# A shorter head, out_b by a matmul row, and the last batches' x loaded beside the last tiles

## The edit

- Head, statistics: the chunks of 20 and 16 tiles become one of 36. VectorE norms batches 0 and 7 (`BY_VECTOR`) and makes the low parts of the mixer's weights, which GpSimd made; four tiles of the last chunk are read before `place_all(0)` in place of twelve.
- Head, TensorE: it starts with 30 products on a tile of ones and has 2 and 3 more between the first batches; it no longer waits for the parameters before the first transpose, and `count(0)` stands behind `turn(3)`.
- `out_b`: GpSimd added it to each batch in the loop. Now GpSimd prepares two rows (a high and a low part, repeated four times) once, and `out_product` begins with a product of 512 columns that adds them in PSUM.
- End: `out_product` and `s_out` of the last batch stand behind the last tile. x of batches 12 to 15 goes to buffers of its own and is loaded earlier, and their results are stored from the y buffer. GpSimd adds x of batches 10 and 11 after the last scatters, and their stores are issued behind the y loads of the tail.

```diff
-        CHUNKS = ((0, 12), (12, 16), (28, 20), (48, 16))
+        CHUNKS = ((0, 12), (12, 16), (28, 36))
+
+        BY_VECTOR = (0, B0[2])
...
         def x_back(b):
 
             if b >= FIN_IN:
-                return by_row(y01[:, (b % SLOTS) * BATCH_ROWS:(b % SLOTS) * BATCH_ROWS + T])
+                return by_row((z[:, :], acc_of(B - 2, 0), vpad[:, 0, PAD:], vpad[:, 1, PAD:])
+                              [b - FIN_IN])
             return y_rows(b)[:, :, 1, :]
...
                 sp.dma_start(half(out_v[b:b + 1].rearrange("a p j d -> (a p) j d"), h),
-                             half(x_back(b), h)).then_inc(s_out[b % SLOTS], 16)
+                             half(y_rows(b), h)[:, :, 0, :]).then_inc(s_out[b % SLOTS], 16)
...
-                else:
-                    sp.wait_ge(s_out[b % SLOTS], 16 * (b // SLOTS))
+                elif b == FIN_IN:
+                    sp.wait_ge(s_zt, B)
+                elif b == FIN_IN + 1:
+                    sp.wait_ge(s_gv, 2 * (B - 2) + 1)
+                elif b == FIN_IN + 2:
+                    sp.wait_ge(s_yl, 2 * B)
...
-            for i in range(TILES, at_step(FIN_IN - 1) + 13):
+            last_out = at_step(FIN_IN - 2) + 11
+            for i in range(TILES, last_out):
                 combine_before(i)
-            for b in range(FIN_IN, B):
-                x_in(b)
+                for b in range(FIN_IN, B):
+                    if i == last_out - (6 if b < FIN_IN + 2 else 1):
+                        x_in(b)
...
                 for h in range(2):
                     y_half_in(b, h)
+            for b in range(FIN_IN - 2, FIN_IN):
+                result_out(b)
...
                 step(nc.gpsimd.tensor_copy(w[:, 0], raw))
-                step(nc.gpsimd.tensor_tensor(out=w[:, 1], in0=raw, in1=w[:, 0].bitcast(F32),
-                                             op=ALU.subtract))
             assert step.n == WEIGHT_STEPS
+            bias = Linked(pool, s_bias)
...
+            bias(nc.gpsimd.tensor_copy(bias_rows[:, :, :], bias_lo.rearrange("p (a d) -> p a d", a=1)
+                                       .to_broadcast([P, S, D])))
...
-                if q % 2 == 1 and q // 2 < B:
-                    add_out_bias(q // 2)
                 scatter_y(q)
                 b = 2 * (q - FIN_QUAD)
-                if 0 <= b - 2 < FIN_IN:
+                if 0 <= b - 2 < FIN_IN - 2:
                     add_x(b - 2)
                     add_x(b - 1)
...
+            add_x(FIN_IN - 2)
+            add_x(FIN_IN - 1)
...
-            normalise(0)
-            turned(0, 2)
+            normalise(1)
+            keep_turned(0)
+            normalise(2)
+            keep_turned(1)
             keep_turned(2)
...
             statistics(0)
             scales(0)
+            normalise(0)
             statistics(1)
             scales(1)
-            read_tiles(CHUNKS[2][0], CHUNKS[2][0] + 12)
+
+            first, end = CHUNKS[2][0], CHUNKS[2][0] + CHUNKS[2][1]
             choose_all(0)
+            read_tiles(first, first + 4)
             place_all(0)
-            statistics(2, 12)
+            statistics(2, 4)
             scales(2)
+            normalise(B0[2])
             choose_all(1)
+            dve.wait_ge(s_mws, WEIGHT_STEPS)
+            for raw, w in SPLIT:
+                V.tensor_tensor(out=w[:, 1], in0=raw, in1=w[:, 0].bitcast(F32), op=ALU.subtract
+                                ).then_inc(s_mwl, 1)
             place_all(1)
-            statistics(3)
-            scales(3)
...
-                elif n == 31 and is_batch(b):
+                elif n == 31 and is_batch(b) and not is_last(b):
                     s_out(b)
...
             experts_schedule(dve.Fori, expert_step)
+            s_out(B - 1)
...
+            def keep_busy(n):
+
+                for _ in range(n):
+                    mm(banks[MA][:, :], chl[:, 0, 0, 0:P], chl[:, 0, 0, :], start=True, stop=True)
+
+            pe.wait_ge(s_warm, 1)
+            keep_busy(30)
             pe.wait_ge(s_const, 2)
-            pe.wait_ge(s_params, 16 * 9)
...
             turn(0)
-            logits_of(0, B0[1] - 1)
-            route_logits(B0[1] - 1)
-            turn(B0[1])
-            logits_of(B0[1], B0[1] + 1)
+            keep_busy(2)
+            turn(1)
+            route_logits(0)
+            keep_busy(3)
+            turn(2)
+            route_logits(1)
+            route_logits(2)
+            turn(3)
             count(0)
+            logits_of(3, 5)
             bias_product()
...
+                mm(banks[MC][:, :], first_two[:, :],
+                   bias_rows[:, :, :].rearrange("p j d -> p (j d)"), start=True, stop=False)
                 for j in range(S):
                     for c in range(CB):
                         last = mm(banks[MC][:, j * D:(j + 1) * D],
                                   gated[:, c, j * P:(j + 1) * P], outw[:, c, :],
-                                  start=(c == 0), stop=(c == CB - 1))
+                                  start=False, stop=(j == S - 1 and c == CB - 1))
...
-                elif n == 13 and is_batch(b):
+                elif n == 13 and is_batch(b) and not is_last(b):
                     out_product(b)
...
             experts_schedule(pe.Fori, expert_step)
 
+            out_product(B - 1)
```

More of the change, by code:

```diff
@@ L109, in recurrent_moe_block @@
             .rearrange("p (j c) -> p j c", c=REC)
-        out_bias = sb("out_bias", [P, D])
+        bias_rows = sb("bias_rows", [P, S, D], F32R)
+        first_two = sb("first_two", [P, P], F32R)
         ident = sb("ident", [P, P])
@@ L154, in recurrent_moe_block @@
         inw_scaled = z[:, :]
+        out_bias, bias_lo = (acc[:, 2 * T + n * D:2 * T + (n + 1) * D] for n in (2, 3))
         xn_t = [vpad[:, 0, 0:T], vpad[:, 1, 0:T]]
@@ L212, in recurrent_moe_block @@
         s_params = sem("params_loaded")
+        s_rw = sem("router_weights_loaded")
         s_mixraw = sem("mixer_weights_loaded")
@@ L215, in recurrent_moe_block @@
         s_const = sem("constants_built")
+        s_warm = sem("ones_for_tensor_engine")
         s_tri = sem("triangle_built")
@@ L228, in recurrent_moe_block @@
         s_xn = sem("batches_normed")
+        s_xnv = sem("batches_normed_by_vector")
         s_xt = sem("xn_transposed")
@@ L245, in recurrent_moe_block @@
         s_mws = sem("mixer_weight_steps")
+        s_mwl = sem("mixer_weights_lo")
         s_bmm = sem("bias_product")
@@ L281, in recurrent_moe_block @@
         s_gv = sem("gated_sum")
-        s_bias = sem("out_bias_added")
+        s_bias = sem("bias_rows_steps")
         s_o = sem("out_product")
@@ L292, in recurrent_moe_block @@
                                                 "result_ready"))
+        s_xl = [sem(f"last_x_loaded_{n}") for n in range(B - FIN_IN)]
         s_out = [sem(f"result_stored_{n}") for n in range(SLOTS)]
@@ L316, in wait @@
                     self.engine.wait_ge(self.counter, self.n)
-        WEIGHT_STEPS = 6
+        WEIGHT_STEPS, BIAS_STEPS = 4, 7
+        SPLIT = ((inw_scaled, inw[:, :, :]),
+                 (mixw_raw, mixw[:, :, :, :].rearrange("p l c n -> p l (c n)")))
         def experts_schedule(fori, step):
@@ L356, in rows_by, with wait_normed, is_last @@
             return n
+        def wait_normed(engine, n):
+            by_vector = len([b for b in BY_VECTOR if b < n])
+            engine.wait_ge(s_xnv, by_vector)
+            if n > by_vector:
+                engine.wait_ge(s_xn, n - by_vector)
         def is_batch(b):
             return not isinstance(b, int) or 0 <= b < B
+        def is_last(b):
+            return isinstance(b, int) and b == B - 1
         def past(b, n=1):
@@ L381, in x_back, with x_loaded @@
             if b >= FIN_IN:
-                return by_row(y01[:, (b % SLOTS) * BATCH_ROWS:(b % SLOTS) * BATCH_ROWS + T])
+                return by_row((z[:, :], acc_of(B - 2, 0), vpad[:, 0, PAD:], vpad[:, 1, PAD:])
+                              [b - FIN_IN])
             return y_rows(b)[:, :, 1, :]
+        def x_loaded(b):
+            return s_xb[b % SLOTS] if b < FIN_IN else s_xl[b - FIN_IN]
         def half(v, h):
@@ L417, in _ @@
                 load_x(n)
-            for dst, src in ((route_w[:, :], w_route),
-                             (gamma_c, gamma.rearrange("(p a) -> p a", a=1)),
+            sp.dma_start(route_w[:, :], w_route).then_inc(s_rw, 16)
+            for dst, src in ((gamma_c, gamma.rearrange("(p a) -> p a", a=1)),
                              (beta_c, beta.rearrange("(p a) -> p a", a=1)),
@@ L426, in _ @@
                              (ld_c, log_decay.rearrange("(c p) -> p c", p=P)),
-                             (out_bias[:, :], out_b.rearrange("(a d) -> a d", a=1)
+                             (out_bias, out_b.rearrange("(a d) -> a d", a=1)
                               .to_broadcast([P, D]))):
@@ L485, in x_in @@
                     sp.wait_ge(s_f0[0], b + 1)
-                else:
-                    sp.wait_ge(s_out[b % SLOTS], 16 * (b // SLOTS))
```

(109 more changed lines are left out.)

## The computation

```python
xn = _layernorm(x)                        # (16, 512, 128)
# mixer
u = (layernorm(xn) * gamma + beta) @ in_w + in_b
g, v = split(u); g = sigmoid(g)
v = causal_dwconv(v, dw_w, dw_b) + (scan(v, sigmoid(log_decay)) @ mix_w + mix_b)
s = xn + (g * v @ out_w + out_b)
# experts: top 2 of 8 by xn @ Wr, weights by a softmax of the two logits
h = silu(xn @ Wg[e]) * (xn @ Wu[e]);  eo = h @ Wd[e] / sqrt(12)
x = x + s * silu(sum of the two weighted eo)
```

## The kernel as it stood

| before | us |
| --- | --- |
| median of 3 runs | 624.72 (624.54 to 625.43) |
| profiled execution, its own time | 625.36 |
| its span | 623.6 |
| TensorE busy | 566.3 (91%) |
| VectorE busy | 509.6 (82%) |
| ScalarE busy | 390.9 (63%) |
| GpSimd busy | 370.2 (59%) |
| first expert tile's transpose (L1623) starts | 69.96 |
| last scatter to `y_tok` (L635) starts | 603.08 |
| last addition of x (L1461) starts | 620.80 |

### Its profile

The page is one execution under the profiler, slowest core; times in us unless marked ns, Lnnn a source line. Parts: engine busy times, 40 slices in busy tenths (PEclk is TensorE's granted clock), DMA queues, the critical chain, the costliest instruction groups (busy, mean ns, idle before and its releaser), DMA issues.

```text
span 623.6 us, 13947 instructions
## 1 busy us (share of the span) xinstructions
PE 566.3 (91%) x3477; PEld 490.3 (79%) x3478; DVE 509.6 (82%) x1155; ACT 390.9 (63%) x874; POOL 370.2 (59%) x336
## 2 busy tenths in 40 slices
PE   0976999999999999999999999999999999989850
PEld 0876788887888788878888888888889898878740
DVE  7779788888888888888877878787878799998825
ACT  2877567666666666656667666666666676746422
POOL 2377678777778777887775434243434346575850
PEclk9999999999999999999999999999999999999995
DMA  8991321212222212222221111111111424454546
GB/s 189 328 284 54 81 71 58 65 55 65 62 66 59 69 51 71 59 65 67 71 57 44 37 35 38 35 35 34 34 34 35 170 74 140 126 162 139 155 145 202
DMA packets 66642, 56.43 MB, mean 90 GB/s; under 512 B 10032, under 2 KB 57520, under 8 KB 66592
## 3 DMA queue, kind: packets, MB, share of 16 engines
q1 hardware_dynamic: 57920, 37.69, 22.4%
q0 software_dynamic: 8672, 18.13, 8.7%
HBM read 33.00 MB, written 22.78 MB: 89 GB/s over the span
## 4 chain that ended last, share of the span: by engine, by line
PE 59%; DVE 14%; POOL 9%; issue 9%; ACT 4%; DMA 2%; SPq 2%; POOLq 0%; DVEq 0%; ACTq 0%
PE bank L1664 12%; PE bank L1475 11%; PE bank L1477 10%; PE bank L1476 10%; PE bank L1654 6%; POOL y_tok L635 4%; PE bank L1593 4%; DVE acc_gates L1291 3%; POOL y L644 3%; POOL y L651 2%; DVE work L1429 2%; ACT xn L682 2%; PE bank L1623 2%; PE bank L1493 1%; DVE vpad L1298 1%
## 5 line engine op out<-in xcount | busy, mean ns | idle before, releaser
L635 POOL DMA_INDIRECT y_tok<-work,to_row x135 | 157.4, 1166 | 142.4 <-ACT work L839 117.4
L597 POOL DMA_INDIRECT sorted_x<-xn,rows x128 | 139.9, 1093 | 49.7 <-issue 37.5
L1291 DVE SCALAR_TENSOR_TENSOR acc_gates<-vpad,params,acc_gates 128x512 f32<-128x512 f32 (+1 forms) x192 | 163.8, 853 | 1.1
L1664 PE MATMUL bank<-dn_w,hid_t 128*128 x1080 | 143.0, 275 | 0.7 <-ACT work L839 0.7
L1664 PEld LDWEIGHTS bank<-dn_w,hid_t 128*128 128x128 f32 x1080 | 131.2, 192 | 1.2 <-issue 0.9
L1475 PE MATMUL bank<-gu_w,xhl 128*128 x270 | 121.4, 450 | 6.4 <-DVE work L1429 4.5
L872 ACT ACTIVATE hid_t<-bank 128x512 f32<-128x512 f32 x135 | 80.4, 596 | 70.4 <-PE bank L1654 69.8
L1477 PE MATMUL bank<-gu_w,xhl 128*128 x270 | 107.2, 397 | 0.0
L1476 PE MATMUL bank<-gu_w,xhl 128*128 x270 | 107.1, 397 | 0.0
L1429 DVE TENSOR_TENSOR work<-work,bank 128x512 f32<-128x512 f32 x135 | 92.3, 683 | 16.2 <-ACT work L865 7.6
L865 ACT ACTIVATE work<-bank 128x512 f32<-128x512 f32 x135 | 80.5, 596 | 13.5 <-PE bank L1477 9.6
(11 more groups left out here) (164 smaller groups left out, 897.0 us busy)
## 6 DMA issues: line engine op xcount, KB each, us to landing
work<-sorted_x SPq DMA_DIRECT2D x135, 66.5 KB, 2.0
y<-y_tok SPq DMA_DIRECT2D x12, 512.0 KB, 5.8
xn<-in_L_attn_x_dram SPq DMA_DIRECT2D x8, 512.0 KB, 6.8
y<-in_L_attn_x_dram SPq DMA_DIRECT2D x16, 256.0 KB, 3.5
out_dram<-y SPq DMA_DIRECT2D x12, 256.0 KB, 2.4
y_tok<-work,to_row POOLq DMA_INDIRECT x135
gu_w<-in_L_ffn_Wg_dram SPq DMA_DIRECT2D x8, 256.0 KB, 7.0
gu_w<-in_L_ffn_Wu_dram SPq DMA_DIRECT2D x8, 256.0 KB, 6.6
```

What stands on the lines that cost most here:

```text
L597: pool.indirect_dma_start(sorted_x, bass.IndirectOffsetOnAxis(ap=rows[:, k, t:t + 1], axis=0), records[:, t, :], None).then_inc(s_sc[b % 2 ...
L635: pool.indirect_dma_start(y_tok, bass.IndirectOffsetOnAxis(ap=to_row[:, t:t + 1], axis=0), y_ring[:, t % RING * D:(t % RING + 1) * D], Non ...
L1291: V.scalar_tensor_tensor(out=a, in0=vpad[:, c, k:k + T], scalar=dww_c[:, c * K + k:c * K + k + 1], in1=a, op0=ALU.mult, op1=ALU.add).then_ ...
L1664: last = mm(banks[YP][:, 0:D], hid_t[:, par, n * P:(n + 1) * P], dn_w[:, bass.ds(w + n * D, D)], start=(n == 0), stop=(n == HB - 1))
```

## A guess before measuring

It took GpSimd's scatters after the places to lead to the first tile, full TensorE to bound the loop, and the last scatters the tail. 624.7 - 6.5 + 3 - 3 gave about 618 us, range 612 to 622.5.

## On the chip

The edit saved 1.4% of the run time.

After the change the kernel takes 616.17 us (median of 4 runs, 615.07 to 617.13) against 625.08 (624.54 to 625.84) for the kernel before in the same comparison: a ratio of 0.9856, 95% interval 0.9831 to 0.9881, so 7.4 to 10.6 us less. The profiled execution has a span of 613.3 us against 623.6.

What follows compares the result with a forecast made beforehand.

Steps and rivals of the forecast that it cites:

- the head 6.5 us less: Start to first expert tile: earlier places start the tile sooner, and ScalarE's normalising keeps up; 6.5 us less.
- the loop 3 us more: Tile loop: fifteen bias products add 3.5 us, removed GpSimd additions give 0.5 us back; 3 us more.
- the end 3 us less: Tail: last scatter about 4 us earlier, 1 us back for stores meeting the y loads; 3 us less.
- The end, order of the work: Tail: with x additions behind the scatters and last projection behind the last tile, the last scatter comes about 4 us earlier.
- The end, 1 us back for the stores of batches 10 and 11: Tail: the stores of batches 10 and 11 meet the y loads, costing 1 us of the gain.
- The loop, the cost of the added product: Tile loop: a three-pass product of 512 columns, starts 0.23 us apart; fifteen add 3.5 us on busy TensorE.
- The loop, what GpSimd's additions had cost: Tile loop: TensorE did not wait for these additions, but they slow VectorE now and then; 0.5 us back.
- Two terms of 3 us: Head, places of the first stage: 3 us from dropping the wait for out_b, 3 us from the earlier count.
- The way to the other side: Whole kernel: first tile gains only 2 us, products cost 6 us, stores eat the tail's gain; 628.5 us; slower 0.08.

## Looking back

### Why the prediction was right, and where it wasn't

The forecast was 618 us with a range of 612 to 622.5, from three terms: the head 6.5 us less, the loop 3 us more, the end 3 us less. The measured 616.17 us lie in the range, but no term had its size: the traces have the head at 2.9 less, the loop at 3.3 less (the last projection counted with the end), and the end at 4.1 less. The head missed by 3.6 us one way, the loop by 6.3 and the end by 1.1 the other way. That the sum came out near is in good part luck.

The main cause of the measured outcome is the end. With the changes to the end alone, the kernel takes 0.9913 of the time before, 5.4 us less; the other two parts together bring some 3.5 (a difference of two ratios whose intervals are 2 and 3 us wide). In that kernel, tile 0's to tile 132's result takes as long as before (515.8 us against 515.6), and tile 132's result to the end of the span takes 22.4 us instead of 27.5.

- **The end, order of the work: right in kind, too large in size.** The forecast put the last scatter about 4 us earlier, because GpSimd's two additions of x and the last projection no longer stand ahead of it. From the result of tile 132 the last scatter starts 4.2 us later instead of 7.0, so 2.8 earlier. With the four x loads moved back beside the last scatters, tile 132's result to the end of the span still takes 24.7 us instead of 27.5, 2.9 us less.
- **The end, what it left out:** the x loads. In the kernel before they were issued at 600.83 us, beside the last scatters, whose landing took 4.15 us in the chain. Loaded early, the landing takes 2.25; moved back by themselves, 3.76, and the stretch from tile 132's result to the end grows by 1.3 us (the whole kernel by about 2). The forecast had no term for it.
- **The end, 1 us back for the stores of batches 10 and 11: not seen.** From the first y load's issue to the end of the span it was 16.3 us before, and 15.7 to 16.9 in the seven kernels with the new end. No run takes these stores by themselves.
- **The loop, the cost of the added product: right.** Fifteen products at 0.23 us, 3.5 us in all. With the product alone left out, the loop took 3.5 us less (508.8 against 512.3).
- **The loop, what GpSimd's additions had cost: the step that failed.** The forecast gave 0.5 us back for them, with no row for that size, and said that they were not what TensorE waited for; its one row was a stretch from 300 to 480 us in which TensorE shows no idle time. But there the additions meet nothing urgent. The chain of waits of the kernel before had three VectorE instructions beside additions, of 1.57, 1.43 and 2.05 us, that take 0.15, 0.28 and 0.75 without one: about 3.9 us more, an estimate that could be read from that trace. With the additions put back in place of the product, the loop took 514.3 us, 5.5 more than with neither. A VectorE tap beside an addition took 2.12 us instead of 0.75, and where the low part of the next tile's x stands behind that tap, the tile came about 1 us later. So the loop got 2.0 us shorter by the swap, where the forecast had it 3 longer.
- **The head, 6.5 us: too much.** Two terms of 3 us were added for the places of the first stage (6 us; nothing was given for the other 0.5), but they came 2.7 us earlier in all, at 28.25 instead of 30.95. Once the wait for out_b is gone, VectorE is busy for 19.7 of the 21.9 us from the first x at 6.4 us to the places. The normalising of batch 0 that it took over is in that list (1.12 us). Of these 2.7 us most were lost again: three of the 24 scatters took 1.97 instead of 0.96 us beside VectorE's low parts of the expert weights, where in the kernel before one did, and the first tile's load was issued at 65.38 instead of 65.71. The first transpose still came 2.6 us earlier, because in the kernel before it was held by TensorE's own list of logits and turned z until 69.96, and the last of these logits now start at 62.13 instead of 65.59. With the low parts cut to 64 of 1,024 columns, the load was issued at 62.55, but the transpose came at 66.93 instead of 67.32, held by that list again. The two bounds lie within 0.8 us, and 6.5 us would have needed both to move. Among kernels with the new head, tile 0's result comes between 77.6 and 78.5 us, against 80.5 and 79.7 with the old one, so the head's gain is 1 to 3 us.
- **The 30, 2 and 3 products on ones**, meant to warm TensorE, were no term of their own, and no gain of theirs shows: without them the kernel took 615.06 us.
- **The way to the other side** was forecast as a first tile that gains only 2 us, products at a full 0.4 us each and no gain at the end (624.7 - 2 + 6 is 628.7 us; it was given as 628.5). Its first step came near, with 2.6 us at the first tile, held by the scatters and the tile's load; the products cost 0.23 us each, and the end gained.

Open: in the loop, 1.3 us of gain came with the head's part of the change, all of it up to tile 25 and 0.9 at tile 25 alone. One of the three slowed instructions of the kernel before stands right ahead of that tile, and with the new head the addition beside it starts at another place; no run shows by itself that this is the cause. Nor was the head's part of the change run alone.

### What to carry to other kernels

An addition on a spare engine is not free because the bottleneck shows no idle time beside it in a quiet stretch: look at the length of the other engine's instructions while it runs, in the iterations where that engine is short of time, and price it there. The chain of waits is the place to start: where an instruction on it is longer than its like elsewhere, look at what runs beside it. At the end of a kernel, whatever the last transfer shares the DMA engines with belongs in the sum, as does every instruction that the issuing engine has in its list ahead of it. And where a head has several lists that end close together, the gain of shortening one is the distance to the next, so read the end of each list before adding gains up.

### What the runs showed of the hardware

- TensorE's clock. In the kernel after, 30 products on ones are followed by transposes, four in 0.60 to 0.63 us, and by router logits of 8 columns each. During those logits, with TensorE busy, the granted clock falls to 0.50, the level of 1.2 GHz (0.71 on average from 17.25 to 17.50 us, 0.50 from 17.50 on). Then TensorE stands idle for 3.76 us, and the next four transposes take 1.09. The clock is 0.50 from 28 to 46 us too, and 1.00 again from 72 us, in the tile loop. In the kernel without the warm products four transposes took 1.09 us as well, but the window has another clock in its records:

```profile
28.00:46.00 18.00, 12.78 (x61) 12.42 (x60) 16.79 (x75) 10.59 (x21) 12.56 (x13) 1.00 1.06 313
```

  TensorE's busy time in it, 12.78 us for 61 instructions, is that of the window at 0.50 above. So a granted clock of 1.00 at the beginning of a trace has to be held against the length of an instruction. The Trainium skill's page "TensorE: Matmul & The Clock Gate", in "Seeing it yourself", warns that the clock's events in a profile have been unreliable; these two windows agree.
- VectorE and GpSimd slow each other both ways: a tap of 0.75 us took 2.12 beside an addition of GpSimd, and a scatter's issue of 0.96 us took 1.97 beside VectorE's subtractions of 1,024 columns, and 0.96 again with 64 columns.
- The last scatter's step in the chain took 2.25 us with no loads of x beside it, 3.76 with four loads of x issued beside it, and 4.15 in the kernel before, which had them there too.
